# Four late loads issued from the queues of two engines

## What was changed

ACT issues the loads of batches 1 and 3, behind its second SiLU for batch 3 of the shared expert and behind its own waits for the scatters; the sync engine keeps batches 0 and 2. Semaphores and destinations stay as they were.

```diff
             for k in range(YSLOT):
                 sp.wait_ge(y_scattered[k], 16 * len(range(k, MAXT, YSLOT)))
-            for b in range(B):
+            for b in range(0, B, 2):
                 sp.dma_start(y_buf[:, b, :, :, :].rearrange("p h k d -> p (h k d)"), y_rows[b]).then_inc(y_loaded[b], 16)
...
             a.activation(soft, soft, ACT.Exp).then_inc(exp_made, 1)
-            for n in range(LAST_BATCH, SHK * B):
-                shared_silu(n)
+            shared_silu(LAST_BATCH)
+            shared_silu(LAST_BATCH + 1)
+            for k in range(YSLOT):
+                act.wait_ge(y_scattered[k], 16 * len(range(k, MAXT, YSLOT)))
+            for b in range(1, B, 2):
+                act.dma_start(y_buf[:, b, :, :, :].rearrange("p h k d -> p (h k d)"), y_rows[b]).then_inc(y_loaded[b], 16)
+            shared_silu(LAST_BATCH + 2)
```

## What the kernel has to compute

```python
x = x + xattn(layernorm(x), ctx, mask)          # 8-bit rounded product, plus mask
t = layernorm(x)
scores = softmax(t @ gate_w.T)
weights, indices = top_k(scores, 2)
for e in range(16):
    w_e = sum(where(indices == e, weights, 0))
    y = y + swiglu(t, w1[e], w3[e], w2[e]) * w_e
z = swiglu(t, sw1, sw3, sw2)                    # the shared expert
x = x + y + z
```

## The kernel as it stood

| | before |
|---|---|
| median of 3 runs | 160.29 us |
| profiled execution, its own time | 161.3 us |
| span of the profiled execution | 159.6 us |
| VectorE busy | 111.5 us (70%) |
| TensorE busy | 123.1 us (77%) |
| q1, the hardware queue: packets, MB | 17328, 24.68 |
| load from `y_pairs`: KB each, median from issue to landing | 512.0 KB, 5.6 us |

### One profiled run, no edit

How to read it: one execution, slowest core, us unless ns; L and a number is a source line. 1 busy time by engine, 2 the same in 40 slices (tenths; PEclk the granted TensorE clock), 3 DMA queues, 4 the chain that set the end, 5 groups by cost and what they waited for, 6 DMA issues and landing times.

```text
span 159.6 us, 2768 instructions
## 1 busy us (share of the span) xinstructions
PE 123.1 (77%) x741; PEld 101.2 (63%) x741; DVE 111.5 (70%) x319; ACT 94.8 (59%) x261; POOL 84.1 (53%) x118
## 2 busy tenths in 40 slices
PE   0266122799999999799999997797999999887700
PEld 0123111558677888476878887696999999875500
DVE  1787899889674786898888885685656555413784
ACT  3373991462736584736889878785766676664000
POOL 6789403148667771037767787773444444460000
PEclk9999999999999999999999999999999999999985
DMA  4899999999999993803224331752333210003953
GB/s 149 230 397 386 201 322 261 315 353 406 395 399 401 405 397 116 136 4 103 60 66 137 111 101 62 166 176 94 94 108 82 80 46 4 0 0 88 375 196 131
DMA packets 21359, 30.14 MB, mean 189 GB/s; under 512 B 7288, under 2 KB 15676, under 8 KB 21216
## 3 DMA queue, kind: packets, MB, share of 16 engines
q1 hardware_dynamic: 17328, 24.68, 47.1%
q0 software_dynamic: 4016, 5.29, 12.2%
HBM read 20.43 MB, written 13.33 MB: 212 GB/s over the span
## 4 chain that ended last, share of the span: by engine, by line
PE 37%; DVE 18%; DMA 17%; issue 11%; POOL 9%; ACT 5%; SPq 0%; POOLq 0%; DVEq 0%; ACTq 0%
PE bank L857 9%; PE bank L987 9%; DMA x<-mask_dram 8%; PE bank L870 5%; DMA lo_raw<-y_pairs 4%; DVE w_lo L222 4%; DMA y_pairs<-mx,ints 3%; POOL y_pairs L331 3%; POOL x_slots L325 2%; PE bank L965 2%; POOL small L304 2%; DVE x L670 2%; DVE stats L521 2%; PE bank L842 2%; PE bank L1000 2%
## 5 line engine op out<-in xcount | busy, mean ns | idle before, releaser
L331 POOL DMA_INDIRECT y_pairs<-mx,ints x31 | 32.3, 1041 | 22.8 <-ACT mx L497 16.4
L987 PE MATMUL bank<-w_hi,xT 128*128 (+1 forms) x92 | 24.1, 343 | 3.4 <-DVE xT L752 2.2
L857 PE MATMUL bank<-r,sw 128*128 128x256 f32 (+1 forms) x96 | 24.7, 406 | 1.0 <-DVE h_plain L585 0.9
L325 POOL DMA_INDIRECT x_slots<-r,ints x14 | 14.9, 1061 | 13.4 <-DVE r L643 9.4
L857 PEld LDWEIGHTS bank<-r,sw 128*128 128x128 f32 (+1 forms) x96 | 17.9, 193 | 4.9 <-DVE h_plain L585 1.8
L222 DVE TENSOR_TENSOR w_lo<-lo_raw,w_hi 128x256 fp32r<-128x256 f32 (+1 forms) x32 | 20.7, 651 | 0.0
L313 POOL DMA_INDIRECT x_slots<-r x16 | 16.8, 1047 | 5.0 <-issue 5.0
L378 ACT ACTIVATE w_hi<-lo_raw 128x256 fp32r<-128x256 f32 (+1 forms) x32 | 19.0, 595 | 0.0
L987 PEld LDWEIGHTS bank<-w_hi,xT 128*128 128x128 f32 x92 | 14.9, 189 | 5.2 <-DVE xT L752 3.9
L752 DVE TENSOR_TENSOR xT<-bank,xT 128x256 fp32r<-128x256 f32 x23 | 9.8, 424 | 11.1 <-ACT xT L477 10.6
L761 DVE TENSOR_TENSOR q_ctx<-q_ctx,bank 128x176 f32<-128x176 f32 x31 | 10.4, 335 | 9.4 <-ACT q_ctx L482 9.4
(11 more groups left out here) (138 smaller groups left out, 306.1 us busy)
## 6 DMA issues: line engine op xcount, KB each, us to landing
lo_raw<-weights_dram SPq DMA_DIRECT2D x16, 480.0 KB, 12.1
x_slots<-lo_raw SPq DMA_DIRECT2D x1, 4144.0 KB, 21.9
xg<-x_slots SPq DMA_DIRECT2D x31, 128.0 KB, 2.1
hi_raw<-weights_dram SPq DMA_DIRECT2D x16, 128.0 KB, 12.8
lo_raw<-y_pairs SPq DMA_DIRECT2D x4, 512.0 KB, 5.6
sw<-shared_dram SPq DMA_DIRECT2D x1, 1088.0 KB, 23.5
x<-x_dram SPq DMA_DIRECT2D x4, 256.0 KB, 3.3
r<-context_dram SPq DMA_DIRECT2D x2, 512.0 KB, 7.1
```

The costliest lines, as they stand in the source:

```text
L325: pool.indirect_dma_start(x_slots, bass.IndirectOffsetOnAxis(ap=spill_i[:, q:q + 1], axis=0), r1[:, i, :], None, bounds_check=MAXT * P - 1 ...
L331: pool.indirect_dma_start(y_dram, bass.IndirectOffsetOnAxis(ap=dest_of[:, j:j + 1], axis=0), yo[:, j % YSLOT, :], None, bounds_check=TOPK ...
L857: last = mm(up_ps[n % 2][0:m, part * S:(part + 1) * S], sw[:, w0:w0 + m], xT_all[:, b, c, :], start=(c == 0), stop=(c == DC - 1))
L987: last = mm(to, half[:, n % 2, c * P:(c + 1) * P], wt[:, bass.ds(e * row + c * UP, UP)], start=(q == 0), stop=(q == 3 * DC - 1))
```

## On the chip

Slower: a run takes 0.61% more time than it did.

| | before | after |
|---|---|---|
| median, 22 runs each | 160.31 us | 161.37 us |
| ratio after to before, 95% interval | | 1.0061, 1.004 to 1.0082 |
| profiled execution: own time / span | 161.3 / 159.6 us | 161.74 / 160.0 us |
| from the last scatter's landing to the start of the first mix | 4.08 us | 5.41 us |

A forecast was written before the change was run, and what follows sets the result against it. The prediction took VectorE's chain of mixes to bound the end, with the loads setting its start. It summed +1.0 us for the late start and -0.51 for the lost wait to about +0.5, 160.8 us, range 160.1 to 161.5.

The forecast's parts named there:

- the class that had a chance of 0.27: Whole kernel: slower by over 0.5%, chance 0.27; within 0.5% had 0.66, faster by over 0.5% had 0.07.
- The end is bound by VectorE's mixes, and the first landing sets their start: End of the kernel: VectorE's chain of mixes bounds it; the loads only set when it may begin.
- Two queues bring no more bytes: Loads at the end: DMA engines were already full, at 418 and 365 GB/s; only who shares them changes.
- ACT issues batch 1 about 0.2 us behind batch 0: Issue of the first two loads: ACT, free at 145.62 us, issues the second about 0.2 us after the first.
- The first two loads then share the engines, which delays batch 0 by an estimated 1.0 us: First two loads: moving side by side, they delay the first landing from 148.96 to about 150.0 us, +1.0 us.
- the 1.4 us that the prediction gave for one load: Each load at the end: 512 KB, estimated to take 1.4 us at about 375 GB/s.
- even sharing of the engines with a slow issue on ACT: Loads at the end: fully even sharing with slow issue on ACT would give 161.4 us; no separate chance given.
- The 0.51 us wait for the third load goes, a credit: VectorE before the third mix: all loads are in or nearly by 153.5 us, so the wait goes, -0.51 us.
- the +0.5 of the sum: End of the kernel: +1.0 us for the late start, -0.51 for the lost wait, so about +0.5 us.
- ACT's last SiLU loses nothing: ACT at the end: its last SiLU starts at 147.92 us, long after two issues of about 0.43 us; no loss.

## Review

### Why the prediction was right in sign and short in size

The main cause of the slowdown is that the load of batch 0, on which VectorE's chain of mixes starts, came to stand second. ACT issued the load of batch 1 at 144.90 us, the sync engine that of batch 0 at 145.15 us; the 512 KB of batch 1 moved nearly whole before those of batch 0, which landed at 150.01 us, and VectorE sat idle 1.60 us for it while batch 1 had been in since 148.6 us. With the two engines' loads swapped alone, so that batch 0 goes first from the same two queues, the kernel took 160.42 us (ratio to the kernel before 1.0014, 0.9985 to 1.0043), where the change had 1.0061 (1.004 to 1.0082); the two intervals barely touch. With the loads left as changed and batch 1 mixed first, the idle time was gone too, and the ratio 1.0026 (0.9988 to 1.0063), which leaves anything from none of the loss to all of it.

The prediction was a time of 160.8 us, in a range of 160.1 to 161.5, and it held a change within 0.5% for the most likely (0.66). Measured were 161.37 us and +0.61%: inside the range and slower, as forecast, but in the class that had a chance of 0.27. Point by point:

- *The end is bound by VectorE's mixes, and the first landing sets their start.* Right: in the changed kernel the first three mixes follow each other without a gap. Against a second trace of the kernel before, whose first three mixes have no gap either, the first mix starts 1.24 us later and the last one ends 1.25 us later.
- *Two queues bring no more bytes.* Right: 418 GB/s from 148 to 149 us in both traces, and 365 against 426 GB/s from 150 to 151, with the engines full in each; a second trace of the kernel before had 426 GB/s in that last window too.
- *ACT issues batch 1 about 0.2 us behind batch 0.* Wrong, and the step that matters. It took the end of the second SiLU, 145.62 us, as the time when ACT is free. In the trace the issue did not wait for the activation ahead of it to run: ACT issued its load at 144.90, before that SiLU started at 144.92.
- *The first two loads then share the engines, which delays batch 0 by an estimated 1.0 us.* The term was mis-sized, as the mechanism was another: one whole load first, then the other. Counted from the start of ACT's last table load, the first mix moved by 1.33 us against the first trace of the kernel before (6.68 - 5.35) and by 1.24 us against a second one (6.68 - 5.44), close to the 1.4 us that the prediction gave for one load. That batch 0 landed at 150.01 us, where the prediction had about 150.0, is luck: the start of ACT's last table load, from which both traces are compared, stands 0.31 us earlier there than in the first trace of the kernel before. The prediction's other way out, even sharing of the engines with a slow issue on ACT, gave 161.4 us, near the measured 161.37; that too is luck, since the issue on ACT was the early one and the first two loads did not share.
- *The 0.51 us wait for the third load goes, a credit.* It went in the traced execution, where the last loads landed at about 152.4 us and the third mix needed its own at about 153.5, but a second trace of the unchanged kernel had no such wait, so the credit is real in some executions only. With it the traces say +0.71 us for the end of the span, without it +1.23; the measured 0.98 lies between, above the +0.5 of the sum.
- *ACT's last SiLU loses nothing.* Right: it starts 4.26 us behind the table load before and after (147.92 - 143.66, 147.61 - 143.35).

In "Queues, rings and completion order" of its page "DMA: Bandwidth & Descriptors", the Trainium skill says that a DMA engine drains a whole packet, typically about 9 to 17 descriptors, from one queue before it switches. By that rule a load of 128 rows, an estimated 8 for each of 16 engines, would go as one piece. The trace agrees for the first pair: 0.52 MB of one queue up to 148 us beside 0.05 MB of the other. The second pair does not show it: its two loads landed only about 0.2 us apart (152.2 and 152.4 us). The same page of the Trainium skill, under "Issuing engines are not separate DMA queues", says that DMAs issued by different engines interleave on the same 16 DMA engines; the trace agrees for the second pair, with 58.7% and 43.6% of the engines from 149 to 150 us. How the pieces lie on each single engine is not in these traces.

One run seems to speak against the order of issue, and need not. With ACT held back by a semaphore until the sync engine had issued batch 0, batch 0 landed first (3.3 us after its issue), yet the kernel stayed slower, ratio 1.004 (1.0009 to 1.0072). But the sync engine had gone on to issue batch 2 at 145.64 us, 0.04 us ahead of ACT's batch 1; the two shared the engines and landed close together, at 152.9 and 153.1 us, and VectorE, which needs batch 1 second, waited 2.78 us for it. That execution was the slowest of its kernel (163.13 us), so the wait of a typical one was not traced. An estimate from the changed kernel: there the two loads that shared the engines landed 2.2 and 2.4 us behind the one before them, and a mix takes 1.8 us, so VectorE would wait 0.4 to 0.6 us; the ratio 1.004 is 0.6 us.

What stays open: why the first two loads, issued 0.25 us apart, went one after the other and the second two, 0.23 us apart, shared the engines. When ACT issued first, by 0.25 us, its load went first, and when the sync engine issued first, by 0.49 us, its own did; whether the sync engine would also win with 0.25 us was not run. And with only the load of batch 3 issued from ACT, the first mix was 0.85 to 0.94 us later than in the two traces of the kernel before, while the times show 0.29 us (ratio 1.0018, 0.999 to 1.0047). So the order of the first two loads is shown as a cause, and by the middle values of the ratios (1.0061, and 1.0014 with the loads swapped) as that of most of the loss; an exact split of the 0.98 us is not shown.

### What to carry to other kernels

When several loads wait on one event and a consumer takes them in turn, the order in which their issues go out matters more than the number of queues: here 0.25 us of head start put a whole 512 KB load in front of the one that was needed first. If two engines issue, give the first-needed load to the one that gets there first, which is read from the sequencer rows of the issue and not from when the engine's last operation ends. Holding the second engine back by a semaphore is not enough when the first one runs on to its next load meanwhile: here the load needed second became the third. A short wait seen in a single trace should be looked for in a second one before its removal enters a sum.

### What the runs showed of the hardware

- An issue on ACT's queue passed the activation ahead of it: issued at 144.90 us, SiLU start 144.92 us; with the two engines' loads swapped it was 144.40 and 144.41.
- After the last scatter landed (144.62 us), ACT's load was issued 0.28 us later and the sync engine's 0.53 us later, behind waits for the same four semaphores. From the start of ACT's last table load, ACT issued at 1.55 to 1.56 us in five traces and the sync engine at 1.79 to 1.80 us in seven. What makes the difference is not shown.
- Two loads from two queues went one after the other when they were the first on the engines (issued 0.25 us apart, landed at 148.6 and 150.0 us), and shared the engines when they stood behind others (issued 0.23 us apart, landed at 152.2 and 152.4 us).
- The landing of the first load varies: it came 3.3 to 3.8 us after its issue in the eight traces of these kernels (3.5 and 3.6 in two of the same kernel).
